# A vision tower on one core: attention scores of two heads at a time in two 64-row tiles of TensorE

## The chip, the cores and the metric

The kernel runs on one NeuronCore of a Trainium2 chip. The core has a matrix engine (TensorE, PE in the profile, its weight loads PEld), a vector engine (VectorE, DVE), a scalar engine for functions of one operand (ScalarE, ACT), a general engine (GpSimd, POOL) and a queue that issues transfers (SyncE, SP). Each engine takes its instructions in the order of its own queue and waits on semaphores for the others. The metric is the time of one execution on the device in microseconds (us), over all 64 images.

## What is computed

64 images of 3x224x224 go through a small vision transformer of 4 layers (196 patches and one class token, width 128, 8 heads of 16), then a second class token is put in front, and four more blocks follow: a retention-like attention, a mixture of experts with tanh-gelu, a linear attention with decay, a mixture of experts with relu. Cut to the parts that the change touches:

```python
patches = x.reshape(B, 3, 14, 16, 14, 16).transpose(0, 2, 4, 1, 3, 5).reshape(B, 196, 768)
h = concat([cls, patches @ conv_w + conv_b], axis=1) + pos_embed
for i in range(4):
    y = layernorm(h, ln1_w[i], ln1_b[i])
    q, k, v = split(y @ qkv_w[i] + qkv_b[i])          # 8 heads of 16
    attn = softmax(einsum('bhnd,bhmd->bhnm', q, k) * 16 ** -0.5)
    h = h + einsum('bhnm,bhmd->bhnd', attn, v).merge_heads() @ proj_w[i] + proj_b[i]
    y = gelu(layernorm(h, ln2_w[i], ln2_b[i]) @ fc1_w[i] + fc1_b[i])
    h = h + y @ fc2_w[i] + fc2_b[i]
```

## The kernel before

Activations lie with the 128 channels on the partitions and the 198 token slots of an image along the free dimension. Two images make a tile of 396 columns (`NC`); a pair of images is worked on by a group. There are two groups, A and B, with buffers of their own (`keysA`, `keysB`, `psA`, `psB`, ...) and four PSUM banks each. The loop runs 4 times (`ITERS`), and each pass carries each group through 4 rounds (`ROUNDS`), so there are 16 rounds of four images.

What each engine does when is written out beforehand. `stream()` lists the operations of one group with what each follows; `TIMES` holds for each a latency, a step and a number that raises or lowers its priority; `merged()` puts the two groups' lists together, always picking the operation that can start first and, among those close together, the one with the higher rank. The result, `ORDER`, is the fixed queue of PE, ACT and DVE. The other group's work fills the waits of the first.

One layer of one group runs so. After the layer norm, four products of 396 columns give queries and keys for heads 0 to 3 and 4 to 7, each head in 32 rows of which 16 carry data and 16 carry a copy (L780). ACT adds the bias (`q_read`, L1023). DVE makes from it a rounded part in `q_parts` (L1162) and a part with both (L1164). Keys are stored once per head: ACT writes the head's 32 rows of `k_high` (`k_read`, L1033, eight of them), DVE the remainder into `k_low` (L1173, eight). All other rows of each head's key tile are zero, which POOL sets at the start of each round (L1331 to L1337), so that a product over all 128 rows meets one head alone.

First the row maxima are found: `smax` (L804) makes four products per head over 128 rows, into two banks, and DVE takes the maximum of both images (`max`, L1181). `max_parts`, `max_rows` (L813) and `q_shift` (L1197) fold the maxima into the queries. Then, per head and image, `st` makes the transposed scores, two products with `k_high` (L828) and two with `k_low` (L830), into bank 0 or 1 in turn, and ACT takes their exponential (`exp`, L1050) into a ring of six buffers. Each four of them are multiplied by the values (`av`, L842, eight products in 32-column tiles, which also give the sums of the exponentials in row 16 of each head). ACT copies the result out of PSUM (`o_read`, L1055), PE spreads the sums over the 32 rows of a head by a product with a constant (`headsum`, L851), ACT turns them into reciprocals by a logarithm and an exponential (`rsum`, L1061 and L1063), DVE multiplies (`o_scale`, L1202), and PE projects (`proj`, L857). The mlp follows (L864, gelu at L1067 with a table of its own, so two table loads of ACT per group and layer, L869).

The convolution of an image is eight products of 196 columns (`conv`, L763), whose moving operand is read from the image as it lies, every 16th element. The images of the next round are loaded by SP (L531) into `arena`, which is the storage of the keys, when the group has come to the gate of its second mixture of experts.

## Time and profile before

| | us |
|---|---|
| median of 3 runs | 7886.99 (7881.01 to 7897.8) |
| the profiled execution, its own time | 7885.45 |
| its span, first to last instruction | 7883.5 |
| PE busy (ends of matmuls are modelled) | 6932.9 (88%) |
| ACT busy | 5426.7 (69%) |
| DVE busy | 3943.7 (50%) |
| POOL busy | 281.2 (4%) |
| table loads of ACT, 588 of 1.283 us | 754 |

Busy times are unions over the whole span, in which stages of different limits follow one another. The first convolution starts 138 us after the span's start, and the four passes take the rest. In one pass a group's rounds follow each other every 478 us. Of these the tower takes some 256 us and the blocks behind it the rest; group B runs 35 to 50 us ahead of group A. A row of the timeline gives the start, the length, the engine, the line, what is written and what is read, and in brackets how long the engine had been idle and what released it. Rows with a count (x4) are several instructions in a row.

### The profile page before, as it was taken

How to read it: one execution, taken by the hardware profiler on the slowest of the kernel's cores; microseconds unless marked ns; L12 is line 12 of the kernel's file. 1: busy time of each engine (PE TensorE's matmuls, PEld its weight loads, DVE VectorE, ACT ScalarE, POOL GpSimd, SP SyncE). 2: the span in 40 equal slices, each digit the busy share in tenths (PEclk: the TensorE clock that was granted, in tenths of full speed). 3: DMA queues.
4: the chain of work that ended last, by engine and by line, in shares of the span. 5: the costliest groups of instructions: out<-in, count | busy, mean ns of one | idle time of the engine just before them, and what ended most of it. 6: DMA issues, size and time to landing. Idle time of an engine off the chain costs nothing. (4 is left out here: it accounts for less than half of the span.)

```text
span 7883.5 us, 118656 instructions
## 1 busy us (share of the span) xinstructions
PE 6932.9 (88%) x42852; PEld 4807.7 (61%) x42852; DVE 3943.7 (50%) x8532; ACT 5426.7 (69%) x11316; POOL 281.2 (4%) x204
## 2 busy tenths in 40 slices
PE   4899898989889899898888989989898898988989
PEld 3656656566565666656556565665656656566665
DVE  3636456364463635546355463644635546364553
ACT  1776767677576776767757577685775757677676
POOL 1000000000000000000000000000000000000000
PEclk9999999999999999999989999999998999999999
DMA  3011020200202002020010201102010020100202
GB/s 86 1 13 15 1 27 1 25 2 1 27 1 25 2 1 27 1 25 2 9 19 1 26 1 13 15 1 26 1 19 9 1 26 1 18 10 1 27 1 26
DMA packets 115836, 105.38 MB, mean 13 GB/s; under 512 B 8020, under 2 KB 113760, under 8 KB 114624
## 3 DMA queue, kind: packets, MB, share of 16 engines
q1 hardware_dynamic: 102240, 91.19, 9.2%
q10 hardware_dynamic: 13024, 6.49, 0.4%
q8 instruction: 367, 6.01, 0.3%
q14 instruction: 205, 1.68, 0.1%
HBM read 91.17 MB, written 6.49 MB: 12 GB/s over the span
## 5 line engine op out<-in xcount | busy, mean ns | idle before, releaser
L1103 ACT ACTIVATE workA<-psA,vec 128x396 f32<-128x396 f32 x768 | 448.0, 590 | 319.6 <-PE psA L952 310.5
L975 PE MATMUL psB<-workB,w 128*128 128x396 f32 x1536 | 642.5, 501 | 0.0
L975 PE MATMUL psA<-workA,w 128*128 128x396 f32 x1536 | 642.0, 504 | 0.0
L1103 ACT ACTIVATE workB<-psB,vec 128x396 f32<-128x396 f32 x768 | 443.7, 590 | 287.4 <-PE psB L952 282.6
L1050 ACT ACTIVATE workB<-psB 99x396 f32<-99x396 f32 x1024 | 485.9, 497 | 180.5 <-PE psB L830 170.6
L1050 ACT ACTIVATE workA<-psA 99x396 f32<-99x396 f32 x1024 | 482.8, 498 | 149.8 <-PE psA L830 137.8
L828 PE MATMUL psA<-q_partsA,keysA 128*99 128x198 f32 x2048 | 487.4, 282 | 109.7 <-ACT workA L1050 62.7
L828 PE MATMUL psB<-q_partsB,keysB 128*99 128x198 f32 x2048 | 498.7, 289 | 79.3 <-ACT workB L1050 65.9
L1181 DVE TENSOR_REDUCE negmA<-psA 99x4 f32<-99x788 f32 x512 | 480.1, 973 | 12.5 <-PE psA L804 9.7
L1181 DVE TENSOR_REDUCE negmB<-psB 99x4 f32<-99x788 f32 x512 | 477.7, 973 | 10.3 <-PE psB L804 5.4
L952 PE MATMUL psA<-workA,w 128*128 128x396 f32 x1024 | 436.7, 511 | 33.6 <-ACT workA L1103 32.3
L952 PE MATMUL psB<-workB,w 128*128 128x396 f32 x1024 | 430.1, 504 | 27.4 <-ACT workB L1103 15.9
L828 PEld LDWEIGHTS psA<-q_partsA,keysA 128*99 128x99 f32 x2048 | 337.3, 165 | 164.7 <-issue 105.1
L830 PE MATMUL psA<-q_partsA,keysA 128*99 128x198 f32 x2048 | 433.5, 256 | 0.0
L830 PE MATMUL psB<-q_partsB,keysB 128*99 128x198 f32 x2048 | 433.0, 257 | 0.0
L1280 DVE SCALAR_TENSOR_TENSOR workB<-psB,vec,qB 128x396 f32<-128x396 f32 x224 | 140.7, 628 | 575.1 <-PE psB L975 573.8
L828 PEld LDWEIGHTS psB<-q_partsB,keysB 128*99 128x99 f32 x2048 | 341.0, 167 | 122.1 <-issue 103.3
L975 PEld LDWEIGHTS psA<-workA,w 128*128 128x128 f32 x1536 | 289.3, 192 | 203.4 <-issue 22.3
L975 PEld LDWEIGHTS psB<-workB,w 128*128 128x128 f32 x1536 | 284.6, 190 | 201.6 <-issue 16.6
L1173 DVE SCALAR_TENSOR_TENSOR keysA<-psA,vec,keysA 16x394 fp32r<-16x394 f32 x512 | 319.2, 623 | 157.9 <-ACT keysA L1033 130.0
L804 PE MATMUL psA<-keysA,q_partsA 128*99 128x198 f32 x2048 | 316.2, 278 | 81.4 <-DVE negmA L1181 41.4
L1173 DVE SCALAR_TENSOR_TENSOR keysB<-psB,vec,keysB 16x394 fp32r<-16x394 f32 x512 | 319.1, 623 | 136.1 <-ACT keysB L1033 126.1
(374 smaller groups left out, 15345.1 us busy)
## 6 DMA issues: line engine op xcount, KB each, us to landing
arenaA<-in_x SPq DMA_DIRECT2D x204, 189.0 KB, 9.8
arenaB<-in_x SPq DMA_DIRECT2D x204, 189.0 KB, 9.6
w<-in_m_w SPq DMA_DIRECT2D x2, 2048.0 KB
out<-workB ACTq DMA_DIRECT2D x16, 198.0 KB
out<-workA ACTq DMA_DIRECT2D x16, 198.0 KB
w<-in_m_w SPq DMA_DIRECT2D x2, 1024.0 KB
wqk<-in_w_qk SPq DMA_DIRECT2D x1, 1024.0 KB
fc<-in_w_fc SPq DMA_DIRECT2D x2, 512.0 KB
```

Source lines behind the costliest of these rows:

```text
L804: mm = pe.matmul(G.ps[0:TT, (i * NB + b) % 4, qt * TOK:(qt + 1) * TOK], G.q_parts[:, i // 4, b * TOK + qt * TT:b * TOK + (qt + 1) * TT], G ...
L828: pe.matmul(o, G.k_high[:, 4 * grp + j, keys_of], G.q_parts[:, grp, b * TOK:(b + 1) * TOK], start=True, stop=False)
L830: mm = pe.matmul(o, G.k_low[:, 4 * grp + j, keys_of], G.q_parts[:, 2 + grp, b * TOK:(b + 1) * TOK], start=False, stop=True)
L952: pe.matmul(bank(G, r % 2), w1[n][:, i, :], src[:, :], start=True, stop=True)\
L975: pe.matmul(bank(G, 2 + e % 2), w2[n][:, i, :], G.hid[:, i % 4, :], start=(f == 0), stop=(f == ft - 1)).then_inc(S["down"], 1)
L1050: act.activation(G.ring[0:TT, i % RING, :], G.ps[0:TT, i % 2, 0:2 * TOK], ACT.Exp, scale=HD ** -0.5).then_inc(S["exp"], 1)
L1103: act.activation(G.hid[:, i % 4, :], bank(G, r % 2), ACT.Gelu_apprx_tanh if n == 0 else ACT.Relu, bias=v("m0_b1" if n == 0 else "m1_b1", i ...
L1173: dve.scalar_tensor_tensor(out=real(G.k_low[r, i, :]), in0=real(bank(G, 2 + i // 4)[r]), scalar=v("qk_b", 4 * n + 2 + i // 4)[r], in1=real ...
L1181: dve.tensor_reduce(G.negm[:, i], src, X, ALU.max, negate=True).then_inc(S["max"], 1)
L1280: dve.scalar_tensor_tensor(out=G.acc if i == 0 else G.sq, in0=bank(G, 2 + i % 2), scalar=v("m0_b2" if n == 0 else "m1_b2", i), in1=G.cb[:, ...
```

## The change

Heads are now scored in pairs. The 128 rows of TensorE are used as two tiles of 64 rows, which hold two heads each (0 and 1 in the upper, 2 and 3 in the lower). Keys are kept twice per four heads, once with the even and once with the odd heads' rows, the others zeroed by a multiplication with a mask (`halves`), for both `k_high` and `k_low`: four tiles of 128 rows instead of eight of 32. So `k_read` is four instructions instead of eight, `k_low` too. Before each `k_low` POOL makes a term from `k_high` (`k_fix`, new, in four free slots of the ring). `q_read` becomes `q_mask`, which writes the masked query straight into `q_parts`, and `q_both` replaces the two instructions of `q_split`. `smax` (now per two heads of one image) and `st` (per two heads) issue the same number of products as before, each over 64 rows and in turn to the upper and the lower tile. Scores go to three banks in turn instead of two, and `av` has the fourth for itself; images are now the outer order, so `proj` of image 0 can go before image 1 is done. `headsum` is gone: DVE's `stream_shuffle` (`o_sum`) spreads the sums from `G.o` into `G.z`, and `rsum` and `o_scale` work on `G.z` in SBUF instead of PSUM.

For the convolution POOL copies the columns of each image side by side (`spread_columns`, 1568 elements on 96 partitions), so that the products read contiguous data; image 0's go to the storage of `q_parts`, image 1's over image 0 in the arena. The clearing of the key tiles shrinks to 16 elements per partition.

`TIMES`, `YIELD`, `AHEAD` and `LOAD_COUNTS` have other numbers, and POOL's `k_fix` takes part in the planning. Of the table:

```diff
-    "conv": {"conv": (5.494, 5.315, -1166.8), "conv_h": (0.362, 0.302, -5659.9)},
+    "conv": {"conv": (2.83, 2.66, 3809.8), "conv_h": (0.362, 0.302, 1091.7)},
-YIELD = 0.061
-AHEAD = -57.2
+YIELD = 0.043
+AHEAD = -28.3
```

The core of the rest:

```diff
+def spread_columns(pool, G, loaded, done):
+    pool.wait_ge(G.x_in, loaded)
+    for b in range(NB):
+        src = G.x[0:CK, b].rearrange("p y (x r) -> p (y x) r", r=PATCH)[:, :, 0:HALF]
+        pool.tensor_copy(G.x_cols[b], src.rearrange("p s j -> p j s")).then_inc(G.columns, 1)
+        pool.wait_ge(G.columns, done + b + 1)
...
-                               G.x[0:CK, i, :, j:j + PATCH * (GRID - 1) + 1:PATCH],
+                               G.x_cols[i][:, j, :],
...
-                            for b in range(NB):
-                                for qt in range(2):
-                                    mm = pe.matmul(G.ps[0:TT, (i * NB + b) % 4, qt * TOK:(qt + 1) * TOK],
-                                                   G.q_parts[:, i // 4, b * TOK + qt * TT:b * TOK + (qt + 1) * TT],
-                                                   G.k_high[:, i, b * TOK:(b + 1) * TOK], start=True, stop=True)
+                            for qt in range(2):
+                                for half in range(2):
+                                    r = slice(64 * half, 64 * half + 64)
+                                    mm = pe.matmul(G.ps[0:TT, 2 * par + half, qt * TOK:(qt + 1) * TOK],
+                                                   G.q_parts[r, grp, b * TOK + qt * TT:b * TOK + (qt + 1) * TT],
+                                                   G.k_high[r, 2 * grp + par, b * TOK:(b + 1) * TOK], start=True, stop=True)
...
-                            if i >= 2:
-                                pe.wait_ge(S["exp"], at["exp"] + i - 1)
+                            if i >= 1:
+                                pe.wait_ge(S["exp"], at["exp"] + 2 * i - 1)
...
+                                for part, keys in enumerate((G.k_high, G.k_low)):
+                                    for half in range(2):
+                                        r = slice(64 * half, 64 * half + 64)
+                                        mm = pe.matmul(G.ps[0:TT, (2 * i + half) % 3, kt * TOK:(kt + 1) * TOK],
+                                                       keys[r, 2 * grp + par, keys_of],
+                                                       G.q_parts[r, 2 * part + grp, b * TOK:(b + 1) * TOK],
+                                                       start=(part == 0), stop=(part == 1))
...
-                            act.activation(real(G.k_high[r, i, :]), real(bank(G, 2 + i // 4)[r]), ACT.Identity,
-                                           bias=v("qk_b", 4 * n + 2 + i // 4)[r]).then_inc(S["k"], 1)
+                            act.activation(real(G.k_high[:, i, :]), real(bank(G, 2 + grp)), ACT.Identity,
+                                           bias=qk_alt[:, n, 1 + par, grp:grp + 1], scale=halves[:, 3 + par:4 + par])\
+                                .then_inc(S["k"], 1)
...
+                            dve.stream_shuffle(G.z[:, image(i % 2)], G.o[:, grp, image(b)], [HD] * 32)\
+                                .then_inc(S["o_sum"], 1)
...
+                            if n == 0 and i == 0:
+                                wait(pool, G.out_done, 16 * rnd)
+                            pool.wait_ge(S["k"], at["k"] + i + 1)
+                            pool.tensor_scalar(real(G.ring[:, 1 + i, :]), real(G.k_high[:, i, :]).bitcast(F32),
+                                               halves[:, 2:3], qk_alt[:, n, 3 + par, grp:grp + 1], ALU.mult, ALU.add)\
+                                .then_inc(S["k_fix"], 1)
+                        elif op == "gate" and n == 1:
+
+                            spread_columns(pool, G, XWAIT * (rnd + 1), NB * rnd)
```

The queue of ACT, in a layer in which group B takes its exponentials (`workB<-psB`) while group A reads queries (`qA`) and keys (`keysA`). Before:

```order
L1023 ACTIVATE qA<-psA,vec 128x396 x2
L1033 ACTIVATE keysA<-psA,vec 32x2x197 x3
L1050 ACTIVATE workB<-psB 99x396
L1055 ACTIVATE qB<-psB 128x198
L1050 ACTIVATE workB<-psB 99x396
L1033 ACTIVATE keysA<-psA,vec 32x2x197
L1038 ACTIVATE vaA<-psA 99x32x16
L1050 ACTIVATE workB<-psB 99x396
L1061 ACTIVATE psB<-psB 128x198
L1063 ACTIVATE psB<-psB 128x198
L1033 ACTIVATE keysA<-psA,vec 32x2x197
L1050 ACTIVATE workB<-psB 99x396 x2
```

and of the change, in such a layer (`q_partsA` is the query, `zB<-zB` is `rsum`):

```order
L1047 ACTIVATE q_partsA<-psA,qk_alt,halves 128x396 x2
L1055 ACTIVATE keysA<-psA,qk_alt,halves 128x2x197 x4
L1071 ACTIVATE workB<-psB 99x396 x2
L1061 ACTIVATE vaA<-psA 99x32x16
L1076 ACTIVATE qB<-psB 128x198
L1071 ACTIVATE workB<-psB 99x396 x2
L1081 ACTIVATE zB<-zB 128x198
L1083 ACTIVATE zB<-zB 128x198
L1071 ACTIVATE workB<-psB 99x396 x2
L1076 ACTIVATE qB<-psB 128x198
L1071 ACTIVATE workB<-psB 99x396 x2
L1081 ACTIVATE zB<-zB 128x198
```

All four reads of the keys now stand in one row, ahead of eight of the sixteen exponentials, where they were spread to the last of them.

The queue of PE, in the second layer of the first round: L804 is `smax` of group A, L828 and L830 the scores of group B, L851 `headsum`. Before:

```order
L804 MATMUL psA<-keysA,q_partsA 99x198 x4
L851 MATMUL psB<-qB,headsum 128x198
L828 MATMUL psB<-q_partsB,keysB 99x198
L830 MATMUL psB<-q_partsB,keysB 99x198
L828 MATMUL psB<-q_partsB,keysB 99x198
L830 MATMUL psB<-q_partsB,keysB 99x198
L804 MATMUL psA<-keysA,q_partsA 99x198 x4
L842 MATMUL psB<-workB,vaB 32x198 x8
L804 MATMUL psA<-keysA,q_partsA 99x198 x4
L828 MATMUL psB<-q_partsB,keysB 99x198
L830 MATMUL psB<-q_partsB,keysB 99x198
```

and of the change, with L830 now `smax`, L855 the scores (eight products, two heads) and L869 `av`:

```order
L869 MATMUL psB<-workB,vaB 32x198 x8
L855 MATMUL psB<-q_partsB,keysB 99x198 x8
L830 MATMUL psA<-keysA,q_partsA 99x198 x4
L855 MATMUL psB<-q_partsB,keysB 99x198 x8
L830 MATMUL psA<-keysA,q_partsA 99x198 x4
L869 MATMUL psB<-workB,vaB 32x198 x8
L830 MATMUL psA<-keysA,q_partsA 99x198 x4
L855 MATMUL psB<-q_partsB,keysB 99x198 x8
L830 MATMUL psA<-keysA,q_partsA 99x198 x4
L869 MATMUL psB<-workB,vaB 32x198 x8
```

`smax` of one group stands between the last score pairs and the `av` of the other, and `headsum` between them is gone.

The queue of POOL at the beginning of a round (`keysA` and `keysB` are the key tiles). Before:

```order
L1331 MEMSET keysB 128x3168
L1332 MEMSET keysB 128x3168
L1337 MEMSET keysB 32x2x2x197 x4
L1331 MEMSET keysA 128x3168
L1332 MEMSET keysA 128x3168
L1337 MEMSET keysA 32x2x2x197 x4
```

and of the change (`spare` is the storage of `q_parts`, L1363 is `k_fix`):

```order
L542 COPY spareB<-arenaB 96x1568
L542 COPY arenaB<-arenaB 96x1568
L542 COPY spareA<-arenaA 96x1568
L542 COPY arenaA<-arenaA 96x1568
L1356 MEMSET keysB 128x16
L1363 TENSOR_SCALAR workB<-keysB,halves,qk_alt 128x2x197 x4
L1356 MEMSET keysA 128x16
L1363 TENSOR_SCALAR workA<-keysA,halves,qk_alt 128x2x197 x4
```

The copies for both groups' next images now stand ahead of the clearing of group B's keys, for which B's first `k_read` of the round waits.

## Rows read from the trace of the kernel before

**Rows 1.** The page: busy time of each engine, share of the span, instructions.
```profile
PE 6932.9 (88%) x42852; PEld 4807.7 (61%) x42852; DVE 3943.7 (50%) x8532; ACT 5426.7 (69%) x11316; POOL 281.2 (4%) x204
```

**Rows 2.** Windows of one round: stretch, its length, then what the second line names.
```profile
core 0: us, PE busy (x) PEld busy (x) DVE busy (x) ACT busy (x) POOL busy (x), PEclk, DMA share, GB/s
606.50:618.00 11.50, 11.39 (x38) 9.22 (x38) 2.48 (x14) 2.01 (x6) 0.00 (x0) 0.68 1.16 126
618.00:654.00 36.00, 35.48 (x174) 22.58 (x173) 26.69 (x44) 23.07 (x45) 8.66 (x6) 0.96 0.03 6
654.00:664.00 10.00, 10.00 (x31) 7.92 (x30) 0.36 (x1) 0.59 (x2) 0.00 (x0) 0.72 0.06 17
664.00:880.00 216.00, 184.23 (x1542) 144.25 (x1541) 141.22 (x255) 171.40 (x399) 8.66 (x6) 1.00 0.00 1
880.00:1005.00 125.00, 115.92 (x551) 73.59 (x551) 36.35 (x117) 95.15 (x174) 0.00 (x0) 1.00 0.00 1
```

**Rows 3.** Timeline of DVE, one steady layer: start us, length us, engine, line.
```profile
716.34 1.16 DVE L1197 SCALAR_TENSOR_TENSOR q_partsB<-qB,halves,psB 128x396 fp32r<-128x396 f32 x2
...
742.80 0.64 DVE L1173 SCALAR_TENSOR_TENSOR keysA<-psA,vec,keysA 16x394 fp32r<-16x394 f32 x1 [0.60 <-ACT keysA L1033]
...
754.47 1.16 DVE L1197 SCALAR_TENSOR_TENSOR q_partsA<-qA,halves,psA 128x396 fp32r<-128x396 f32 x2 [0.80 <-PE psA L813]
...
777.99 1.16 DVE L1197 SCALAR_TENSOR_TENSOR q_partsB<-qB,halves,psB 128x396 fp32r<-128x396 f32 x2
```

**Rows 4.** Timeline of ACT in the same layer.
```profile
725.73 1.28 ACT L999 ACT_TABLE_LOAD   x1
...
738.83 0.85 ACT L1050 ACTIVATE workB<-psB 99x396 f32<-99x396 f32 x2
...
739.92 1.19 ACT L1033 ACTIVATE keysA<-psA,vec 32x394 fp32r<-32x394 f32 x2
...
749.62 1.41 ACT L1067 ACTIVATE workB<-psB,vec 128x198 f32<-128x198 f32 x4
```

**Rows 5.** Timeline of PE, scores and the product behind them.
```profile
701.83 0.25 PE L828 MATMUL psA<-q_partsA,keysA 128*99 128x198 f32 x1
701.92 0.25 PE L830 MATMUL psA<-q_partsA,keysA 128*99 128x198 f32 x1
702.11 0.88 PE L842 MATMUL psA<-workA,vaA 99*32 99x198 f32 x16
```

**Rows 6.** Timeline of PE, linear attention in 32-row tiles.
```profile
2014.52 0.83 PE L952 MATMUL psB<-zB,w 128*128 128x396 f32 x2
2015.18 0.83 PE L975 MATMUL psB<-workB,w 128*128 128x396 f32 x2
...
2017.12 0.94 PE L924 MATMUL psA<-qA,arenaA 32*99 32x198 f32 x16
```

**Rows 7.** Timeline of PE, the convolution of one image.
```profile
606.73 5.55 PE L763 MATMUL psB<-arenaB,cw 96*128 96x196 f32 x16
```

**Rows 8.** Groups by form, ACT: bias alone, and bias with scale.
```profile
L1023 ACT ACTIVATE qB<-psB,vec 128x396 f32<-128x396 f32 x128 | 74.6, 590 | 32.6 <-PE psB L780 29.0
...
L1117 ACT ACTIVATE workA<-zA,vec 128x396 f32<-128x396 f32 x16 | 11.5, 716 | 0.0
```

**Rows 9.** Timeline of POOL: part of the clearing of B's key tiles.
```profile
623.64 3.41 POOL L1337 MEMSET keysB<- 32x788 f32 x4
```

**Rows 10.** Tile arenaA, SP queue: issue of group A's next images, and landing.
```profile
L531 SPq DMA_DIRECT2D arenaA<-in_x x12: 316/317/380, 598.7 to 604.2; - x12
...
DMA to landing us min/median/max: 3.7/9.8/15.3
```

**Rows 11.** Timeline of ACT: group B's first key reads of a round.
```profile
625.88 2.40 ACT L1033 ACTIVATE keysB<-psB,vec 32x394 fp32r<-32x394 f32 x4
```

**Rows 12.** Timeline of DVE, a cast beside POOL's memset, and one alone.
```profile
624.45 0.97 DVE L1162 CAST q_partsB<-qB 128x396 fp32r<-128x396 f32 x1 [0.82 <-ACT qB L1023]
...
732.68 0.37 DVE L1162 CAST q_partsA<-qA 128x396 fp32r<-128x396 f32 x1
```

337 lines of the change are left out of this document (169 added, 168 removed).

## The prediction, made before the change was run

> **What bounds the kernel now.** The page comes first: PE is busy 88% of the span, ACT 69% [rows 1]. That points to PE, but it is a mean over stages. The windows of one round part them [rows 2]. At the round's edges (606 to 664 us) PE has no gap, and its clock is at the lower level in part: 0.68 and 0.72 around the convolutions, against 1.00 in the tower. From 880 to 1005 PE is busy 115.92 of 125 us. In the tower (664 to 880) PE is busy 184.23 of 216, ACT 171.40, DVE 141.22; there nobody is full, and a chain sets the pace. One layer of both groups is the distance of two `q_shift` of group B, 716.34 to 777.99: 61.65 us, with A's at 754.47 [rows 3]. Scaled from the window (216/61.65 = 3.504), it holds 52.6 us of PE, 48.9 of ACT and 40.3 of DVE.
>
> The chain of such a half layer is seen on ACT [rows 4]. The table of the exponentials is back at 727.01 (725.73 + 1.28). The last of B's sixteen exponentials ends at 739.68, 12.67 later. Among them stand A's key reads of 0.60 each (1.19 for two), which the order spreads to the very end, so DVE gets the last key at 742.80 and ends A's last `k_low` at 743.44 [rows 3], 16.43 after the table. Eight maxima follow, and A's `q_shift` at 754.47 comes 11.03 behind them. B's gelu starts at 749.62, 9.94 after B's last exponential. So two chains meet: scores, projection, gelu of one group, and keys, maxima, `q_shift` of the other. The change touches both.
>
> **Scores in two row tiles.** The number of products stays. One follows the next after 0.09 us (701.83, 701.92) [rows 5]. If the two tiles run side by side, a pair costs about what one costs. The nearest rows are the linear attention: two records of 396 columns over 128 rows take 0.66 us (2014.52 to 2015.18), so 0.165 for 198 columns; sixteen of 198 columns in 32-row tiles take 0.94, or 0.059 each [rows 6]. So row tiles do overlap here. With eight heads' worth of `smax` (32 products) and of `st` (64) a group and layer has 96 at 0.094, 9.0 us; both groups 18.0. Halved, PE falls from 52.6 to about 43.5 a period, and without headsum and with less waiting for banks to 36 to 42. Against this stand tile changes. From a full product to the 32-column tiles of `av` the step is 0.19 instead of 0.09 (701.92 to 702.11) [rows 5], so 0.09 to 0.1 for a change. The queue of PE holds 1568 more changes of tile form over the run: 141 us of PE's time, some 1.1 us a group and layer. It lies in PE's gaps of the tower, so I put it at nothing there and take it out of the edges' gain below. The Trainium skill (TensorEngine Tiling (Array Packing), Key Properties) says that a change of tiling mode drains TensorE. By a whole record's length of 0.25 us instead of 0.09 the 1568 would be 390 us of PE, still mostly in the gaps; the row shows the smaller price.
>
> **Convolution.** 16 records take 5.55 us, 0.35 each [rows 7]; with columns side by side 196 of them take 0.165 by the 396-column row [rows 6], 2.7. Saved: 2.7 x 4 images = 10.7 a round, all on PE's full stretch. Should the clock stay at the lower level, it is half: 5.
>
> **ACT's stretch of exponentials.** It loses the difference of seven key reads at 0.60 (the eighth is outside) and four (-1.8), and gains four exponentials at 0.4 that now lie inside (+1.6), 0.2 for the masks as scale and 0.2 for one more `o_read`. 12.67 + 0.2 = 12.9; I take 13.5, since three banks for pairs leave ACT waiting a little. The price of a scale beside the bias is bounded by the forms: 590 ns with bias alone from PSUM, 716 ns with both from SBUF [rows 8], so 0 to 0.13 per instruction. Behind the last exponential headsum's trip (about 0.5) is gone: 9.94 becomes 9.4. Gelu 1.41 and the reload 1.28 follow [rows 4]. Sum: 13.5 + 9.4 + 1.4 + 1.3 = 25.6 a half, to 26.1 with a small wait.
>
> **The other group's keys.** All four reads now stand ahead of half the exponentials, so they end about 10 us after the table. `k_fix` on POOL has no row. Its lower bound is the memset: 3.41/4 for 788 elements, 0.43 for 394 [rows 9]; the upper is twice DVE's 0.64 for `k_low` on the same 394 [rows 3], 1.28. I take 0.7, nearer the row of POOL itself. Then `k_low` ends at 12.2, `q_shift` is 10.6 behind (the maxima, 8 x 0.9, are the same in number and size), at 22.8, and the first exponential can go at 24.7. That is just under 25.6. The mlp chain is late next, and the period is 2 x 26.1 = 52.2 instead of 61.65: **9.4 us** less. PE's 36 to 42 fit below, and ACT's 2 x 22.6 too (24.4 of before, less four key reads of 0.60, and 0.1 for each of six scales).
>
> **The edges.** 618 to 654 and 880 to 920 are PE-bound [rows 2], with one group in a tower layer. They hold some two more group layers, of which each loses half of its 9.0 of scores and headsum's 1.3 (four products of 198 columns, 2 x 0.165 each by [rows 6]) and gains 1.1 of tile changes: 2 x 4.7 = 9.4. I take 8 a round, as the other engines are not far behind there.
>
> **POOL.** The copies of a round (four of 1568 elements) stand ahead of the clearing of B's keys, which B's first `k_read` waits for. At the memset's rate a copy is 1.4 us, at three times it 4. The last of A's images lands up to 15.3 us after an issue at 598.7 to 604.2 [rows 10], so at about 619. B's first key read is now at 625.88 [rows 11] and would come some 5 us sooner through the shorter convolution: 619 + 2 copies + a small memset is 622 to 627. Cost 0 to 4 us a round, I take 2. Before the loop the four copies cost 8 us once at most.
>
> **Sum.** A round has three steady periods: 3 x 9.4 + 8 + 10.7 - 2 = 44.9; times 16 is 718, less 8 is 710. The profiled execution has a span of 7883.5 and an own time of 7885.45, the median is 7886.99. 7885 - 710 = **7175 us**.
>
> **Rivals.**
> (a) *The tiles of scores take turns.* They are 64 rows, not 32, and write 99 partitions of different banks. Then a pair stays at 0.19, PE at 52.6 + 2.2 a period; with little idle time the period is about 56, saving 5.6 instead of 9.4, and the edges save 2: with 4 for POOL's wait and its like, 16 x (17 + 2 + 10.7 - 4) = 411, about **7480**. Against it: 0.059 in [rows 6].
> (b) *The clock falls in the tower.* PE there was busy 85% at 1.00 [rows 2]; the change leaves it near 75% with gaps. In [rows 2] it fell to 0.68 and 0.72 where the strided products ran, so a stretch of lower clock elsewhere is possible. If a third of the layers have 0.8, some 11 us a round come back: **7350**.
> (c) *ACT alone is the bound.* Both chains are hidden, POOL's wait too, and the period is ACT's 45.2 with small gaps, 46.6; saved 15 x 3 + 8 + 10.7 + 2 = 66 a round: **6840**.
> (d) *Slower: `k_fix` is slow.* It is a POOL instruction with two per-partition operands, followed by `k_low` of the same tile, four in a row on the keys' chain. At 2.9 us each the keys' chain is 4 x 2.2 = 8.8 us longer than above, a half takes 24.7 + 8.8 = 33.5 and the period 67, 5.4 more than before. Three of them use up the 16.7 that edges and convolution save, so it decides from 2.9, more than twice the upper bound of 1.28. At 3.2 another 2.4 x 3 x 16 = 115 come on top, with some waits less elsewhere: **7990**.
> (e) *DVE and POOL shut each other out.* A cast beside a memset took 0.97, alone 0.37 [rows 12]: 0.6 more. The new `o_scale` reads two SBUF operands, and POOL now works in each layer. If an instruction of DVE on the chain is held 0.6 us once per group and layer (128 times), 77 us come back: **7250**. The Trainium skill (SBUF — State Buffer, SBUF: two separate sides) has such a rule: a DVE instruction with two SBUF inputs and a GpSimd instruction that reads SBUF exclude each other for their whole length. The memset reads nothing, so the row isn't quite that case.
> (f) *The time stays*, because a chain that I took as shortened is hidden behind another: within 0.2% of 7887.
>
> **Chances.** Forecast (7050 to 7300) 0.55; (a) 0.10, (b) 0.13, (c) 0.09, (d) 0.03, (e) 0.08, (f) 0.02. A measurement of this kernel can tell about 0.2% from no change. Faster is all but (d) and (f), and a small part of the rest: 0.94; same 0.02; slower 0.04. The range takes in (a), (b), (e) and the better part of the way to (c): 6900 to 7480. The bounds of the unknown costs lie within: 4 instead of 2 for POOL's wait is 32 us, the lower clock at the convolutions 85, `k_fix` at 1.28 puts the keys' chain at 24.7 + 2.3 = 27.0 where 26.1 is taken, 0.9 x 2 x 3 x 16 = 86.
>
> **What will show it.** In the profile after: pairs of scores at starts 0.09 to 0.12 apart for two, or 0.19 (a); `q_shift` of B to the next, 52 instead of 61.65, and which of keys and gelu comes last before it; the length of `k_fix`; the granted clock of a tower window, 1.00 or less (b); a convolution record of 2.8; an idle time of ACT before B's first key read of a round, released by POOL; DVE instructions of 0.97 beside POOL. The round should be 433 instead of 478. Wrong would be the whole if the two-tile scores run one behind the other, or if idle time of PE merely moves to a wait for `k_low`.

## The result, and the profile after

The changed kernel took **7217.84 us** (median of 4 runs, 7202.92 to 7231.82) against 7884.14 us for the kernel before, a ratio of 0.9153 (95% interval 0.9142 to 0.9165). The forecast was 7175 with a range of 6900 to 7480: 43 us too low, with a gain of 667 where 710 was expected. The profiled execution has a span of 7213.7 us, 669.8 less than that of before.

The page's line of busy times after:

```profile
PE 6242.7 (87%) x41828; PEld 4024.4 (56%) x41828; DVE 3670.8 (51%) x8793; ACT 5022.7 (70%) x10740; POOL 547.2 (8%) x624
```

The groups by form of ACT, of the key reads and of the masked queries (form, count, busy us, mean ns, idle before), as in [rows 8]:

```profile
L1055 ACT ACTIVATE keysA<-psA,qk_alt,halves 128x394 fp32r<-128x394 f32 x256 | 153.2, 682 | 1.3 <-PE psA L804 1.3
...
L1047 ACT ACTIVATE q_partsB<-psB,qk_alt,halves 128x396 fp32r<-128x396 f32 x128 | 82.3, 674 | 19.9 <-PE psB L804 19.9
```

And those of POOL, `k_fix` and a copy of columns:

```profile
L1363 POOL TENSOR_SCALAR workB<-keysB,halves,qk_alt 128x394 f32<-128x394 f32 x256 | 169.5, 676 | 1267.8 <-ACT keysB L1055 1267.8
...
L542 POOL COPY spareB<-arenaB 96x1568 f32<-96x1568 f32 x17 | 48.8, 2873 | 3079.6 <-DMA arenaB<-in_x 3079.6
```

PE is busy 87% now and ACT 70%: the shares of [rows 1] hardly moved, since all engines lost work along with the span. A read of ACT with a mask as scale takes 0.67 to 0.68 us where bias alone takes 0.59 [rows 8]. `k_fix` takes 0.676 us (0.7 was taken), a copy of columns 2.9 to 3.1.

The round, in the stretches that answer to [rows 2] (core, us, then PE, PEld, DVE, ACT, POOL, the granted clock):

```profile
582.00:594.00 12.00, 11.55 (x54) 8.67 (x53) 5.31 (x10) 6.76 (x15) 6.04 (x4) 1.00 0.41 50
618.00:628.00 10.00, 9.76 (x90) 8.11 (x91) 1.91 (x7) 5.45 (x15) 0.13 (x1) 1.00 0.08 23
628.00:840.00 212.00, 178.01 (x1668) 124.94 (x1668) 132.52 (x292) 172.65 (x417) 18.53 (x28) 0.97 0.00 1
```

Both convolutions (582 and 618) now run with a clock of 1.00, where [rows 2] had 0.68 and 0.72. The tower lost none of its density: PE 178 of 212 us, ACT 173.

`q_shift` and the `k_low` between in one steady layer, timeline of DVE, as in [rows 3]:

```profile
672.71 0.63 DVE L1212 SCALAR_TENSOR_TENSOR q_partsB<-q_partsB,halves,psB 128x396 fp32r<-128x396 f32 x1 [0.43 <-PE psB L839]
...
686.72 2.60 DVE L1188 SCALAR_TENSOR_TENSOR keysA<-psA,halves,workA 128x394 fp32r<-128x394 f32 x4 [0.75 <-POOL workA L1363]
...
700.44 1.16 DVE L1212 SCALAR_TENSOR_TENSOR q_partsA<-q_partsA,halves,psA 128x396 fp32r<-128x396 f32 x2
...
726.34 1.16 DVE L1212 SCALAR_TENSOR_TENSOR q_partsB<-q_partsB,halves,psB 128x396 fp32r<-128x396 f32 x2
...
752.24 1.16 DVE L1212 SCALAR_TENSOR_TENSOR q_partsA<-q_partsA,halves,psA 128x396 fp32r<-128x396 f32 x2
```

ACT in the same layer, as in [rows 4]:

```profile
676.92 1.28 ACT L1020 ACT_TABLE_LOAD   x1
...
685.24 2.39 ACT L1055 ACTIVATE keysA<-psA,qk_alt,halves 128x394 fp32r<-128x394 f32 x4
687.51 0.90 ACT L1071 ACTIVATE workB<-psB 99x396 f32<-99x396 f32 x2
...
692.03 0.89 ACT L1071 ACTIVATE workB<-psB 99x396 f32<-99x396 f32 x2 [0.37 <-PE psB L855]
...
701.44 0.74 ACT L1087 ACTIVATE workB<-psB,vec 128x198 f32<-128x198 f32 x2
```

From `q_shift` of B to the next of B it is 53.63 us, from A's to the next of A's 51.80, where it was 61.65. The table is back at 678.20. B's last exponential ends at 692.92, 14.7 later (13.5 foretold); the gelu comes 8.5 behind it (9.4); A's last `k_low` ends at 689.32, 11.1 after the table (12.2), and `q_shift` at 700.44 is 11.1 behind that (10.6). The two chains arrive within 1.0 us of each other. Behind the gelu the table is back at 704.11 (702.83 + 1.28), 25.9 after the last time, where 25.6 to 26.1 was foretold.

PE with scores of two heads (L855, eight records) and what follows them, as in [rows 5]:

```profile
678.86 0.62 PE L855 MATMUL psB<-q_partsB,keysB 64*99 64x198 f32 x8 [1.28 <-ACT workB L1071]
679.41 0.94 PE L796 MATMUL psA<-workA,meanm 128*128 128x198 f32 x4
680.28 0.62 PE L855 MATMUL psB<-q_partsB,keysB 64*99 64x198 f32 x8
680.83 0.88 PE L869 MATMUL psB<-workB,vaB 99*32 99x198 f32 x16
```

The convolution of B's two images on PE, as in [rows 7]:

```profile
581.60 2.82 PE L787 MATMUL psB<-spareB,cw 96*128 96x196 f32 x16
584.26 2.82 PE L787 MATMUL psB<-arenaB,cw 96*128 96x196 f32 x16
```

Eight records of 64 rows take 0.62 us, and what is next starts 0.55 after the first of them, 0.069 a record where it was 0.09 (701.83 to 701.92). That 0.55 holds a change of tile form in both cases shown, to a product over 128 rows (L796) and to `av` in its 32-column tiles (L869), so it doesn't say what the scores alone take. The single records do: those of L855 at 680.28 start two by two, within 0.003 us of each other, at 0, 0.171, 0.262 and 0.358 us, and `av` 0.185 behind the last pair. So a pair of 64-row products takes the 0.09 us of one product over 128 rows, and the first and the last step are longer. An image's convolution takes 2.66 from start to start; 16 records at the 0.333 of the kernel before are 5.33.

### The profile page after: what moved, and what is told of

Its sections match the earlier page's. It is cut to its first block and busy times, and to the rows that moved or that the text cites. A ratio compares the mean times of both kernels' runs of the same rounds, so it can differ in the third digit from the quotient of the medians.

```text
span 7213.7 us, 115796 instructions
## 1 busy us (share of the span) xinstructions
PE 6242.7 (87%) x41828; PEld 4024.4 (56%) x41828; DVE 3670.8 (51%) x8793; ACT 5022.7 (70%) x10740; POOL 547.2 (8%) x624
## 5 line engine op out<-in xcount | busy, mean ns | idle before, releaser
L1071 ACT ACTIVATE workB<-psB 99x396 f32<-99x396 f32 x1024 | 458.4, 506 | 113.9 <-PE psB L855 104.7
L1071 ACT ACTIVATE workA<-psA 99x396 f32<-99x396 f32 x1024 | 457.1, 503 | 32.0 <-PE psA L855 31.2
L855 PE MATMUL psA<-q_partsA,keysA 64*99 64x198 f32 x4096 | 314.0, 271 | 101.4 <-ACT workA L1071 97.7
L996 PEld LDWEIGHTS psA<-workA,w 128*128 128x128 f32 x1536 | 281.9, 191 | 194.2 <-issue 22.0
L855 PE MATMUL psB<-q_partsB,keysB 64*99 64x198 f32 x4096 | 322.6, 277 | 68.1 <-ACT workB L1071 61.5
L1304 DVE SCALAR_TENSOR_TENSOR workB<-psB,vec,qB 128x396 f32<-128x396 f32 x224 | 140.6, 628 | 453.3 <-PE psB L996 449.7
L855 PEld LDWEIGHTS psA<-q_partsA,keysA 64*99 64x99 f32 x4096 | 232.9, 164 | 221.7 <-issue 203.7
L1029 ACT ACTIVATE workB<-hB 128x198 f32<-128x198 f32 x288 | 99.3, 365 | 358.1 <-DVE hB L1166 205.4
L855 PEld LDWEIGHTS psB<-q_partsB,keysB 64*99 64x99 f32 x4096 | 239.1, 168 | 187.5 <-issue 169.0
L1304 DVE SCALAR_TENSOR_TENSOR workA<-psA,vec,qA 128x396 f32<-128x396 f32 x224 | 140.8, 628 | 318.9 <-PE psA L996 317.0
L973 PEld LDWEIGHTS psA<-workA,w 128*128 128x128 f32 x1024 | 189.2, 191 | 180.9 <-ACT workA L1123 47.5
L796 PE MATMUL psB<-workB,meanm 128*128 128x198 f32 (+1 forms) x768 | 239.9, 406 | 50.8 <-ACT workB L1029 35.1
```

Source lines behind the costliest of these rows:

```text
L796: pe.matmul(o, meanm[:, :], G.sq[:, cols], start=True, stop=True)\
L855: mm = pe.matmul(G.ps[0:TT, (2 * i + half) % 3, kt * TOK:(kt + 1) * TOK], keys[r, 2 * grp + par, keys_of], G.q_parts[r, 2 * part + grp, b ...
L973: pe.matmul(bank(G, r % 2), w1[n][:, i, :], src[:, :], start=True, stop=True)\
L996: pe.matmul(bank(G, 2 + e % 2), w2[n][:, i, :], G.hid[:, i % 4, :], start=(f == 0), stop=(f == ft - 1)).then_inc(S["down"], 1)
L1029: act.activation(G.sq[:, cols], (G.h if kind == "ln_h" else G.z)[:, cols], ACT.Square).then_inc(S["sq"], 1)
L1071: act.activation(G.ring[0:TT, i % RING, :], G.ps[0:TT, i % 3, 0:2 * TOK], ACT.Exp, scale=HD ** -0.5).then_inc(S["exp"], 1)
```

## The experiments

Each run was compared with the kernel before on the same chip. The last column is the distance to the changed kernel: the ratio less 0.9153, times 7885 us. The median of the kernel before lay between 7882 and 7904 us from one chip to the next, so differences of some 20 us say little there. All edits are made in the changed kernel. Except in read_on_dve the fixed queues stay as they were planned for the change: a loss is that of a part taken out of this order, and can be larger than what the part brought on the way from the kernel before.

| kernel | median us | ratio to before, interval | against the changed kernel |
|---|---|---|---|
| changed kernel | 7217.84 | 0.9153 (0.9142 to 0.9165) | |
| strided_conv | 7372.24 | 0.9339 (0.9323 to 0.9354) | +147 |
| full_rows | 7351.66 | 0.9307 (0.9292 to 0.9323) | +121 |
| two_banks | 7535.74 | 0.9529 (0.9513 to 0.9545) | +296 |
| headsum_back | 7829.62 | 0.9900 (0.9881 to 0.9919) | +589 |
| four_undone | 8151.08 | 1.0310 (1.0293 to 1.0327) | +912 |
| fix_twice | 7906.47 | 1.0010 (0.9997 to 1.0024) | +676 |
| fix_twice_warm | 7854.19 | 0.9965 (0.9951 to 0.9979) | +640 |
| fix_memset | 7216.86 | 0.9157 (0.9142 to 0.9173) | +3 |
| no_gelu_table | 7129.94 | 0.9029 (0.9013 to 0.9045) | -98 |
| read_on_dve | 7372.87 | 0.9352 (0.9337 to 0.9368) | +157 |
| warm_all | 7232.58 | 0.9179 (0.9163 to 0.9194) | +21 |
| warm_first | 7211.01 | 0.9116 (0.9101 to 0.9131) | -29 |

**Convolution as before.**

```diff
-                                pe.wait_ge(G.columns, NB * (rnd - 1) + i + 1)
+                                pe.wait_ge(G.x_in, XWAIT * rnd)
-                                               G.x_cols[i][:, j, :],
+                                               G.x[0:CK, i, :, j:j + PATCH * (GRID - 1) + 1:PATCH],
-                            spread_columns(pool, G, XWAIT * (rnd + 1), NB * rnd)
```

> The changed kernel with one part undone: the convolution reads the image as it lies (every 16th element) and POOL copies no columns. Theory: a strided record costs 0.33 us by itself where a contiguous one costs 0.165, so 2.7 us come back for each of four images in each of 16 rounds, 171 us less POOL's small waits: about 7380 (7330 to 7400), and the records are 0.33 apart even where the granted clock is 1.00. Rival: the lower clock made the records slow, not the stride; then they stay near 0.17 at full clock, or the clock falls again around the convolution, and the time is below 7300.

It cost 147 us; the forecast of 7380 is about 160 over the changed kernel. The timeline of PE with both images' 32 records:

```profile
582.19 10.76 PE L786 MATMUL psB<-arenaB,cw 96*128 96x196 f32 x32
```

Three stretches of it (us, busy us, records, granted clock, DMA share, GB/s):

```profile
582.20:585.20 3.00, 3.00 (x10) 1.00 1.19 121
585.20:588.20 3.00, 3.00 (x11) 0.77 0.64 96
588.60:592.60 4.00, 4.00 (x14) 0.50 0.00 0
```

Ten records start in 3 us at a clock of 1.00 and fourteen in 4 us at 0.50: 0.3 each either way. Taken over all convolutions of this kernel, the median distance is 0.331 us at the upper level (467 records) and 0.331 at the lower (493); in the kernel before it is 0.333 at both. With the columns side by side it is 0.166 at the upper level (952 records) and 0.327 at the lower (41). So the stride holds the record at 0.33 whatever the clock, and the low clock around the old convolution cost the convolution nothing. The rival (the clock made it slow) falls.

**Products over 128 rows.**

```diff
-                                        r = slice(64 * half, 64 * half + 64)
+                                        r = slice(0, D)
```

(in `smax` and in `st`)

> The changed kernel with the same order, but each product of smax and st runs over all 128 rows instead of 64 (the scores are those of two heads added, so the output is not the reference's). Theory: 64-row tiles run side by side, 0.053 us a product, and over 128 rows they are 0.094 apart as before: 96 products a group and layer x 0.04 = 3.9 us of PE. The tower's period is set by ACT, so it grows by 2 to 4 us only, the edges by their full share: 16 x (3 x 3 + 8) = 270, about 7490 (7350 to 7600). Rival: ACT's new order brings it all, the row tiles nothing: below 7270.

+121 instead of +270: at the lower edge of the stated range, and clear of the rival (below 7270). The scores of two heads on PE:

```profile
679.83 1.04 PE L855 MATMUL psB<-q_partsB,keysB 128*99 128x198 f32 x8
680.71 0.85 PE L885 MATMUL psA<-zA,fc 128*128 128x198 f32 x4
```

0.88 us from start to start instead of 0.55, 0.11 a product, so 64-row tiles save 0.04 us of it, and not half. This run has the same queue without the change of tile form behind the scores, and so shows what that change costs. At the upper clock products over 128 rows follow each other after 0.094 us, as pairs of 64-row products do in the changed kernel (0.096 in the median). From the last record of eight scores to the fc2 product behind it (L890, full form) it is 0.184 us in the changed kernel and 0.091 here. From the start of a projection over four `smax` products to the start of the next projection it is 0.618 us there and 0.539 here (84 of each): for so short a run the changes of form cost more than the pairing saves. For eight scores between two products of the mlp it is 0.808 and 1.038. The steady layer is 55.5 us long instead of 51.8 (its maxima take 10.8 instead of 9.7). But the clock was at its lower level for 167 us of the span instead of 373, and this gives part of the loss back. It was not tried apart from the products, and how much of the 150 us that are missing from the forecast is due to the changes of form and how much to the clock stays open.

**Two banks instead of three.**

```diff
-pe.wait_ge(S["exp"], at["exp"] + 2 * i - 1)
+pe.wait_ge(S["exp"], at["exp"] + 2 * i)
-G.ps[0:TT, (2 * i + half) % 3, ...]
+G.ps[0:TT, (2 * i + half) % 2, ...]
```

> The changed kernel with two banks under the pairs of scores instead of three, so that a pair may be written only when both exponentials of the pair before are done. Theory: between the last exponential of a pair and the first of the next ACT then waits for one pair of products (0.55 us) and the two handovers unless another read stands between; in eight pairs about half of it shows, 3 us a half layer: 16 x 3 x 2 x 3 = 290, about 7500 (7350 to 7650). Rival: ACT's other reads fill these waits, or the keys' chain is last anyway: below 7270.

+296, as foretold. ACT between the exponentials of one group:

```profile
704.67 0.89 ACT L1071 ACTIVATE workB<-psB 99x396 f32<-99x396 f32 x2
706.05 0.34 ACT L1076 ACTIVATE qB<-psB 128x198 f32<-128x198 f32 x1 [0.49 <-PE psB L869]
707.29 0.89 ACT L1071 ACTIVATE workB<-psB 99x396 f32<-99x396 f32 x2 [0.91 <-PE psB L855]
...
709.89 0.34 ACT L1076 ACTIVATE qB<-psB 128x198 f32<-128x198 f32 x1 [1.05 <-PE psB L869]
```

Waits of 0.49 for `av`, 0.91 for the scores and 1.05 for `av`. In the first half of the stretch, where key reads and the layer norm's functions stand between, the waits are shorter (0.79 and 0.16). The granted clock fell as well, to 0.946 from 0.974, and how much of the 296 us that is was not tried. In this layout the third bank is worth more than the row tiles. It isn't a gain over the kernel before in the same measure: with two banks that one wrote a head's scores while the exponential of the head before ran, and a pair on two banks leaves none spare. PE's idle time before the scores that ended with an exponential is 129 us in the kernel before, 159 in the changed one and 416 here. The third bank pays for the pairing.

**Headsum on PE again.**

```diff
+                        elif op == "o_sum":
+                            pe.wait_ge(S["o"], at["o"] + i + 1)
+                            pe.matmul(piece(G, 3, 0, 1), headsum[:, :], G.o[:, grp, image(b)], start=True, stop=True)
...
-                                pe.wait_ge(S["o"], at["o"] + i)
+                                pe.wait_ge(S["o_norm"], at["o_norm"] + i)
```

> The changed kernel with the sums spread by a product with the constant on PE, as before the change, in place of DVE's shuffle; the product stands in PE's queue where the shuffle stood in the common order, takes the second half of av's bank, and av waits for the scaling before it. Theory: the trip over PE costs some 0.5 us more than the shuffle's 0.37 beside it, and each av waits for the scaling before it (ACT's two functions and DVE's product, about 1.2 us later than the read). Four a half layer, of which one or two are on a chain: 16 x 3 x 2 x 1.5 = 145, about 7360 (7280 to 7500). Rival: the scalings lie beside other work: below 7260.

+589 where 145 was expected. PE's queue in a steady layer shows why (L871 is `av`, L832 `smax` of the other group, L881 headsum):

```profile
766.78 0.34 PE L832 MATMUL psB<-keysB,q_partsB 64*99 64x198 f32 x4
768.56 0.88 PE L871 MATMUL psA<-workA,vaA 99*32 99x198 f32 x16 [1.44 <-DVE qA L1235]
769.37 0.43 PE L832 MATMUL psB<-keysB,q_partsB 64*99 64x198 f32 x4
...
772.49 1.24 PE L871 MATMUL psA<-workA,vaA 99*32 99x198 f32 x16 [1.43 <-DVE qA L1235]
```

Since the sums share `av`'s bank, each `av` waits for the scaling before it: 1.44 and 1.43 us of idle PE, three times a half layer. What stands behind that `av` in PE's queue is the other group's `smax`, and its maxima, 9.7 us long in the changed kernel, take 14.4 in the median.

But the run doesn't put the old headsum back. The kernel before had two banks for `av` and its sums and took their halves in turn, so an `av` waited only for the scaling two before. Here all of it shares one bank, as the scores keep three, and each `av` waits for the scaling just before it. The groups of `av` on PE (count, busy us, mean ns, idle before), in the kernel before and in this one:

```profile
L842 PE MATMUL psB<-workB,vaB 99*32 99x198 f32 x4096 | 225.5, 337 | 6.7 <-DVE qB L1202 6.7
L871 PE MATMUL psB<-workB,vaB 99*32 99x198 f32 x4096 | 252.1, 367 | 163.1 <-DVE qB L1235 154.2 <-ACT workB L1080 8.9
```

With group A it is 6.7 us of waiting for a scaling in the kernel before and 308.4 here. So the 589 us are the price of headsum on PE beside three banks of scores. What the shuffle brought against the kernel before, where this wait was nearly absent, is not shown. There PE stood idle for 128 us before headsum itself, for the read of `av`, and that is gone; and the shuffle lets three banks go to the scores without the wait of `av`. The product itself, the wait and the clock, which fell to 0.932, were not tried apart.

**Four parts undone at once** (the four edits above).

> The changed kernel with four parts undone at once: strided convolution without POOL's copies, products over all 128 rows (two heads' scores added, so the output is not the reference's), two banks, headsum on PE. What is left of the change is the keys in four tiles with k_fix, ACT's order with the key reads in one row, images as the outer order, and the numbers of the table. Theory (the four are most of the gain, and losses add): 7218 + 154 + 134 + 290 + 145 = about 7940, the gain all gone (7750 to 8000). Rival (the four key reads in a row, ahead of half the exponentials, bring half of the gain or more by themselves): below 7600.

8151 us, 3.1% over the kernel before. The four losses alone add to 1153, together they are 912: they share waits. So what stays of the change (four key tiles with `k_fix`, all key reads in one row, images outer, the new numbers of the table) brings nothing in this kernel. It would be too much to say that it is slower than the kernel before by itself. This kernel has waits that the one before hardly has: PE is idle 291 us before `av` for the scaling just before it (6.7 before), and 353 us before the scores for exponentials, as a pair has no spare bank (129 before), while one of the four banks lies unused under scores and `av`. So the rival, that the key reads alone bring half of the gain, is not confirmed and not refuted; for that they would have to be tried with the kernel before's banks.

**`k_fix` twice, and three times the `smax` products with it.**

```diff
+                            pool.tensor_scalar(real(G.ring[:, 1 + i, :]), ...).then_inc(S["k_fix"], 1)
+                            pool.wait_ge(S["k_fix"], at["k_fix"] + 2 * i + 1)
                             pool.tensor_scalar(real(G.ring[:, 1 + i, :]), ...).then_inc(S["k_fix"], 1)
-                            dve.wait_ge(S["k_fix"], at["k_fix"] + i + 1)
+                            dve.wait_ge(S["k_fix"], at["k_fix"] + 2 * i + 2)
```

> The changed kernel with every k_fix of POOL issued twice (same values), the second behind the first. k_fix is 0.68 us, so four take 2.7 us more on the chain from key read to q_shift. Theory: that chain and the one through ACT (exponentials, projection, gelu) are nearly level in the tower (q_shift of A at 700.44, gelu of B at 701.44), so most of the 2.7 shows in each half layer: 16 x 3 x 2 x 2 = 190 and some at the edges, about 7410 (7320 to 7520). Rival: ACT alone sets the pace and the keys have slack: below 7260.

It took the whole gain: +676, where 190 was expected. DVE in one half layer:

```profile
736.07 0.63 DVE L1188 SCALAR_TENSOR_TENSOR keysA<-psA,halves,workA 128x394 fp32r<-128x394 f32 x1 [1.53 <-POOL workA L1367]
737.50 0.63 DVE L1188 SCALAR_TENSOR_TENSOR keysA<-psA,halves,workA 128x394 fp32r<-128x394 f32 x1 [0.81 <-POOL workA L1367]
...
740.37 0.63 DVE L1188 SCALAR_TENSOR_TENSOR keysA<-psA,halves,workA 128x394 fp32r<-128x394 f32 x1 [0.81 <-POOL workA L1367]
...
740.92 0.37 DVE L1221 STREAM_SHUFFLE zB<-qB 128x198 f32<-128x198 f32 x1
```

ACT in the same:

```profile
737.31 0.38 ACT L1076 ACTIVATE qB<-psB 128x198 f32<-128x198 f32 x1
...
741.33 0.37 ACT L1081 ACTIVATE zB<-zB 128x198 f32<-128x198 f32 x1 [2.86 <-DVE zB L1221]
```

The four `k_low` now span 736.07 to 741.00 instead of 2.6 us. B's shuffle (L1221) stands behind them in DVE's queue: B's sums have been read out since 737.69 (L1076), the shuffle runs at 740.92, and ACT's next function for B waits 2.86 us. The same lateness of `k_low` holds PE:

```profile
738.22 0.62 PE L855 MATMUL psB<-q_partsB,keysB 64*99 64x198 f32 x8 [0.19 <-ACT workB L1071]
741.14 0.65 PE L830 MATMUL psA<-keysA,q_partsA 64*99 64x198 f32 x4 [2.30 <-DVE keysA L1188]
741.72 1.55 PE L869 MATMUL psB<-workB,vaB 99*32 99x198 f32 x16
...
745.55 1.55 PE L869 MATMUL psB<-workB,vaB 99*32 99x198 f32 x16 [0.70 <-issue]
```

PE waits 2.30 us at the second `smax`, with B's `av` queued behind. And from here the clock is low: `av` takes 1.55 us instead of 0.88. The window of the tower around it (columns as in [rows 2]):

```profile
680.00:840.00 160.00, 131.95 (x1052) 91.30 (x1054) 87.87 (x184) 108.31 (x257) 26.75 (x40) 0.79 0.00 1
```

In all, from the first key read to the last `k_low` it is 7.2 us instead of 4.1, the maxima behind take 12.1 instead of 9.7, and a half layer is 32.3 instead of 25.9.

For the second run:

```diff
+                            for again in range(3):
                                 for qt in range(2):
                                     for half in range(2):
```

> k_fix issued twice, as in the run before it (7906 us), and in addition each group of smax products issued three times over (same data to the same place, so no new wait and 64 more short products a group and layer, 3.4 us of PE). In the run with k_fix twice the granted clock was 0.895 over the span and 0.79 in a tower stretch, and a tower layer of both groups took 64.9 us instead of 51.8. Theory (the lengthened keys' chain costs about its own 3 us a half layer, the rest comes from the lower clock that PE gets in the gaps it leaves): with PE kept busy in these gaps the clock is back at 0.97 or more and a tower layer takes 56 to 59 us, the time is about 7500 (7400 to 7600). Rival (the chain alone costs it all, the clock is only a symptom): the time stays at 7900 or grows with the added products.

The clock came back to 0.953 (738 us at the lower level instead of 1664), and the time hardly moved: -36. The maxima still take 12.1 us in the median. The added products (64 a group and layer, 3.4 us of PE, 435 us in all) stand in the same queue, so this does not settle how much the clock alone cost in the first run. It does settle that a higher clock, got in this way, gives next to nothing back, and the forecast of 7500 was wrong.

**`k_fix` as a memset.**

```diff
-                            pool.tensor_scalar(real(G.ring[:, 1 + i, :]), real(G.k_high[:, i, :]).bitcast(F32),
-                                               halves[:, 2:3], qk_alt[:, n, 3 + par, grp:grp + 1], ALU.mult, ALU.add)
+                            pool.memset(real(G.ring[:, 1 + i, :]), 0.0)
```

> The changed kernel with each k_fix replaced by a POOL memset of the same 394 elements, which reads nothing (the low part of the keys, and so the output, is not the reference's). In the changed kernel 36 of DVE's 448 additions of two SBUF operands (L1309) ran beside POOL and took 0.6 to 3.26 us instead of 0.57. Theory (a DVE instruction with two SBUF inputs and a POOL instruction that reads SBUF exclude each other): those beside the memset are 0.57, those beside POOL's copies of image columns still take up to 3.26. Rival (any POOL instruction holds DVE up): long ones beside the memset too. The time: the memset is some 0.25 us shorter, so the keys' chain by 1.0 us a half layer, which gives 16 x 3 x 2 x (0.3 to 1) = 30 to 100 us: 7150 (7100 to 7215).

It brought nothing: 0.43 us instead of 0.68, and the time is the same. From the first key read to the last `k_low` it is 3.7 instead of 4.1, but the first maximum comes 0.6 behind instead of 0.2, since `smax` waits for the read of v as well. So the cost of `k_fix` is flat below 0.68 us and steep above. The run could not test the rival on DVE: no addition of two SBUF operands ran beside a memset of `k_fix` at all. The trace of the changed kernel tells more. DVE beside two copies of POOL:

```profile
4509.91 0.57 DVE L1318 TENSOR_SCALAR arenaA<-psA 128x396 f32<-128x396 f32 x1 [3.70 <-PE psA L932]
4510.57 0.63 DVE L1304 SCALAR_TENSOR_TENSOR workB<-psB,vec,qB 128x396 f32<-128x396 f32 x1
4511.24 3.26 DVE L1309 TENSOR_TENSOR q_bfB<-q_bfB,workB 128x396 f32<-128x396 f32 x1
4514.42 0.56 DVE L1318 TENSOR_SCALAR arenaA<-psA 128x396 f32<-128x396 f32 x1
```

POOL in the same stretch:

```profile
4508.27 2.88 POOL L542 COPY spareB<-arenaB 96x1568 f32<-96x1568 f32 x1 [188.39 <-DMA arenaB<-in_x]
4511.21 2.85 POOL L542 COPY arenaB<-arenaB 96x1568 f32<-96x1568 f32 x1
```

The addition of two SBUF operands (L1309) began 0.03 us after POOL's second copy, took 3.26 us instead of 0.57 and ended 0.44 behind it (4514.50 against 4514.06). Of 448 such additions 36 ran beside a copy, 32 of them 0.70 us or longer; the 412 others took 0.57 at most. L1304, with one operand in PSUM, ran beside POOL 49 times and kept its 0.63, as at 4510.57 here.

**No table for gelu.**

```diff
-                            act.activation(G.hid[:, f, image(i)], piece(G, 0, i, f), ACT.Gelu,
+                            act.activation(G.hid[:, f, image(i)], piece(G, 0, i, f), ACT.Exp,
```

(with no table load before or behind it)

> The changed kernel with gelu computed as an exponential (the output is not the reference's), so that the two table loads of each group and layer are gone: 2 x 1.28 us x 128 = 329 us of ACT's time. Theory: ACT's chain sets the tower's period; it falls from 51.8 towards 47 and the time by 16 x 3 x 4 = 190 to 250, about 7000 (6950 to 7060). Rival: the keys' chain or PE sets it and table loads lie in its shadow: above 7150.

-98 where 190 to 250 was expected: of 329 us of ACT's work less than a third shows. A steady layer is 51.0 to 52.6 us, as against 51.8. So ACT's work is not the bound of the tower. A reading that fits is that one group's own chain is (key read, maxima, `q_shift`, exponentials, projection, mlp), in which ACT and DVE are two links; no run shows it by itself.

**The read of `av` on DVE.**

```diff
-        o.append(add("act", "o_read", i, av[i]))
+        o.append(add("dve", "o_read", i, av[i]))
```

> The changed kernel with o_read (four per group and layer, 0.34 us each) on DVE instead of ACT; the order is planned anew by the same table. Theory: in the tower ACT is the bound, and a half layer is shorter by up to 1.4 us: 16 x 3 x 2 x 1 = 100 less, about 7120 (7050 to 7200). Rival: the read now queues behind maxima of 0.97 us on DVE, av's bank comes free later, and the maxima themselves come later: 7220 to 7400.

+157: the rival. The steady layer takes 56.7 us instead of 51.8, and from the first key read to `q_shift` it is 16.2 instead of 15.2. The reads now stand among DVE's work there; of the 2.4 us that a half layer has grown, this is 1.0, and the rest was not looked into. Here the queues were planned anew.

**More products where the clock was low.** A window in the first round of a pass in the changed kernel:

```profile
175.00:205.00 30.00, 23.93 (x216) 16.78 (x220) 19.80 (x34) 11.86 (x31) 0.00 (x0) 0.53 0.00 1
```

```diff
+                            for again in range(2):
+                            for again in range(3 if rnd == 0 and n == 0 else 1):
                                 for qt in range(2):
```

The first line is that of warm_all, the second that of warm_first.

> The changed kernel with each group of smax products issued twice over, nothing else. It adds 32 products a group and layer, 1.7 us of PE x 128 = 218 us of PE, in gaps where PE waits for DVE's maxima. Theory: the granted clock was at its lower level for 373 us of the changed kernel, mostly at the start of each pass (30.7 us at a time) and in single 3.4 us stretches; some of these go, worth up to half their length. Gain of 30 to 100 in the clock against a loss of 20 to 80 in the edges, where PE is the bound: 7190 (7130 to 7260). Rival (clock plays no part): 7260 to 7330.

> The changed kernel with smax products issued three times over, in the first layer of a pass's first round alone (8 of 128 group layers), where the granted clock was at its lower level for 30.7 us at a time in three of four passes. Theory (the low stretch there comes from PE's gaps and slows what follows): it shortens to some 14 us, as in the run with all 128 rows, worth up to 8 us a pass, 7190 (7175 to 7215). Rival: the low stretch falls where PE waits for transfers or DVE anyway: 7210 to 7240, no difference.

`warm_all` halved the time at the lower level (189 us instead of 373) and brought nothing: +21, with intervals that touch. `warm_first` put them only where the 30 us at 0.53 stood. Its window there:

```profile
173.00:203.00 30.00, 24.89 (x371) 19.40 (x368) 20.79 (x40) 15.96 (x44) 0.00 (x0) 0.94 0.01 2
```

The clock there is 0.94, and B's second `q_shift` comes 49.7 us after the first instead of 55.8 (4.3 to 6.1 less in the four passes). But the whole first round is only 1 to 4 us shorter, 11 in all four together. The ratio of 0.9116 (0.9101 to 0.9131) is the lowest of the kernels that compute the reference, and its interval ends 0.0011 below that of the changed kernel; yet the medians (7211.01 and 7217.84) are 7 us apart, and the profiled span is 7225.6 against 7213.7. The two were not timed side by side. A gain of more than some 10 us is not shown.

## Why the prediction was right, and where not

**The period of the tower.** 52.2 foretold, 51.8 and 53.6 measured. The two chains came out well as wholes: 14.7 + 8.5 = 23.2 us from the table to the gelu for 22.9 foretold, and 22.2 to `q_shift` for 22.8. Inside them terms are off by up to 1.2 us and cancel (14.7 for 13.5 and 8.5 for 9.4; 11.1 for 12.2 and 11.1 for 10.6), which is luck. **The convolution**: 2.7 us an image saved foretold, 2.7 measured (5.33 to 2.66); put back, the old one costs 147 us, where 10.7 less POOL's 2 in 16 rounds, less 8 once, made 131. **`k_fix`**: 0.7 foretold, 0.676 measured. **Row tiles**: they run side by side, a pair in the 0.09 us of one product, at half the price as foretold, and rival (a) falls. With the changes of form eight products take 0.55 us where the same kernel with 128 rows needs 0.88, 0.6 of it. The way out of the 64-row form costs 0.09 us (0.184 instead of 0.091), the price that was taken from [rows 5]. The Trainium skill (TensorEngine Tiling (Array Packing), Key Properties) says that a change of tiling mode drains TensorE; what shows of it here is this 0.09, and not the whole record of 0.25 that the prediction also reckoned with. The way in costs more: a group of four `smax` products takes 0.618 us in 64-row tiles and 0.539 over 128 rows, though pairing saves two steps of 0.094. That makes 0.27 us for in and out together, 0.13 a change where 0.09 was taken (an estimate from these rows), so the term of the changes was mis-sized by some half.

**POOL's wait** was mis-sized: the 2 us a round are 0. ACT's first key read of a round waits 1.7 us for the memset in the whole run. POOL is idle until group A's transfers have landed and copies from 586.95; the copies (2.9 us each, within the bound of 1.4 to 4) end at 592.73 in the round shown, just ahead of the read at 592.95.

**The sum** was 43 us too good. From one convolution of B to the next it is 430 to 440 us in a pass's second and third round, for 478 before: 38 to 48 less, 44.9 foretold. In the first round of a pass it is 429 to 435 for 468 to 472, 36 less in the mean of four, and 4 x 8.6 = 34 of the 43 are that. In the first of them the distances from B's convolution over its four `q_shift` to the next convolution are 35.9, 55.8, 47.4, 53.0 and 240.3 us, for 54.1, 54.7, 62.9, 61.6 and 235.0 before: the gain is missing in the second and in the last. In the second the clock lies at its lower level for 24 to 31 us, in each of the four passes; rival (b) had such a loss in the steady layers, and filling this one moved the round by 1 to 4 us only. Why the last, the blocks behind the tower, is 5 us longer in these rounds stays open. The preamble took 11 us more (the first convolution at 149.2 instead of 138.3), 8 foretold.

**Rival (d)'s point of decision was wrong**, the largest miss of a step. That "it decides from 2.9" us for a `k_fix` supposed that only the keys' chain grows. Two in a row (1.44 us for each tile of keys, the wait between included) already took all of the gain. The chain's own growth is 3.1 us a half layer, as that step has it; but `k_low` holds the shuffle of the other group in DVE's queue and its `av` in PE's, so that the two chains no longer lie side by side, and the maxima are 2.4 us slower. The chance given to it was small, and it did not come; its threshold was half of the stated one.

**Headsum** is not settled. The working gave its end 0.5 us a half layer and 1.3 at the edges. The 589 us of its return are no measure of these terms, since they hold a wait of `av` for the scaling just before it (308 us of idle PE) that the kernel before had for 6.7 us only. What the run shows is that the third bank and the shuffle go together: the prediction counted the bank and didn't ask what the sums would do beside it.

**The port rule** (e): the mechanism is there, the place is another. The Trainium skill (SBUF — State Buffer, SBUF: two separate sides) says that a DVE instruction with two SBUF inputs and a GpSimd instruction that reads SBUF exclude each other for the whole instruction. The 3.26 us above agree with it in each point, also in that the forms with a PSUM operand are untouched. The new `o_scale` kept its 0.36 us in all 512 cases, as POOL never worked beside it; what was hit is the addition of the mixture of experts beside the column copies, 32 us of DVE in all, in a stretch where DVE has room.

What was least foreseen is how the parts hang together. The prediction added them up; taken out one at a time the four cost 1153 us, 1.7 times the whole gain, and three of them, the pairs in row tiles, the third bank and the sums outside PSUM, share the same four banks. Taken out of this layout the bank (296) and the shuffle (589) cost more than the row tiles (121). How the gain over the kernel before is divided among them no run shows.

## What to carry to other kernels

Where two streams share in-order queues, the price of a longer step is not its own length: ask what of the other stream stands behind it in each queue that waits for it. A step can be free to shorten and ruinous to lengthen (`k_fix` at 0.43, 0.68 and 1.44 us: 0, 0 and 676 us), so a new helper on a slow engine deserves a run with it doubled. The buffers that make room for a faster product may matter more than the product itself. And a part that is put back into a changed kernel is not the old part unless its buffers come back with it: compare the idle time before it with that of the kernel before (6.7 us against 308 for `av`) before its loss is called its worth.

## What the runs showed of the hardware

A product whose moving operand is read with every 16th element takes 0.33 us for 196 columns at both levels of the granted clock; side by side it takes 0.166 at the upper and 0.327 at the lower. Two products of 198 columns in 64-row tiles take the 0.09 us of one over 128 rows at the upper level; leaving the form adds 0.09, and four of them between two full products took longer (0.618 us) than four over 128 rows (0.539). A DVE addition of two SBUF operands stands still for the whole of a POOL copy (0.57 becomes up to 3.26 us), one with a PSUM operand does not. More busy products raised the granted clock from 0.895 to 0.953 over a span and from 0.53 to 0.94 in one stretch, and the time hardly followed (36 us, and 11 in the rounds concerned).
